# Attention and experts in one pipeline: another table of which side job runs at which step

### What is the reference?

```python
xn = layernorm(x)                                  # x: 16 batches, 512 tokens, 128 features
q, k, v = split_heads(xn @ qkv_w.T)                # 16 heads of 8
scores = alpha * tanh(q @ k.T / beta)              # per head, 512 x 512, causal
soft, hexc = tanh(xn @ hex_w.T), tanh(xn @ q6_w.T) # 6 codes each
scores += lam * (soft @ soft.T) / 2
scores += scale * einsum('bid,hde,bje->bhij', hexc, Mh, hexc) / 6
out = softmax(causal(scores)) @ v
attn = out @ out_w.T
e = argmax(xn @ Wr.T + br)                         # one of 8 experts for each token
ffn = relu(xn @ W1[e].T + b1[e]) @ W2[e].T + b2[e] # 128 -> 512 -> 128
x + attn + ffn
```

### Which lines change?

The operand of the values' matmul becomes 9 columns wide instead of 32, and its clearing goes. The codes' operand becomes 128 columns wide, padded with zeros. At step 3 `mixed` comes before `turn_outputs`. v goes from step 5 to step 4, q from step 4 to step 9. The expert jobs change steps and banks, and the queue of DMA issues follows: x is loaded at the head of the batch, q is stored and loaded later.

```diff
-        hexT = sb("hexT", [P, 64])
+        hexT = sb("hexT", [P, P])
-        V1 = [sb(f"V1_{i}", [P, TT, H, HP]) for i in range(2)]
+        V1 = [sb(f"V1_{i}", [P, TT, H, HD + 1]) for i in range(2)]
...
-ATTN_JOBS = [(0, "p", "k"), (0, "m", "codes"), (3, "m", "mixed"), (4, "p", "q"), (5, "m", "v")]
+ATTN_JOBS = [(0, "p", "k"), (0, "m", "codes"), (3, "m", "mixed"), (4, "m", "v"), (9, "p", "q")]
...
-F_JOBS = [(1, "m", "fxA"), (4, "m", "h0A"), (5, "p", "h1A"), (9, "p", "h2A"), (9, "m", "y0A"), (10, "p", "y1A"), (10, "m", "y2A"),
-          (11, "m", "fxB"), (13, "m", "h0B"), (14, "p", "h1B"), (14, "m", "h2B"), (15, "p", "y0B"), (18, "m", "y1B"), (19, "m", "y2B")]
+F_JOBS = [(1, "m", "fxA"), (4, "p", "h0A"), (5, "p", "h1A"), (9, "m", "h2A"), (10, "p", "y0A"), (10, "m", "y1A"), (13, "m", "y2A"),
+          (11, "m", "fxB"), (14, "p", "h0B"), (14, "m", "h1B"), (15, "p", "h2B"), (15, "m", "y0B"), (18, "m", "y1B"), (19, "m", "y2B")]
...
-                            m = mm(pv[j * HP:(j + 1) * HP, qs:T], V1[b % 2][:, kt, q * QH + j, :],
+                            m = mm(pv[j * HP:j * HP + HD + 1, qs:T], V1[b % 2][:, kt, q * QH + j, :],
...
-                    m = mm(ps[0:64], hexT[:], xTr[pn][:], start=True, stop=True)
+                    m = mm(ps[:], hexT[:], xTr[pn][:], start=True, stop=True)
...
-                    if c == 3:
-                        turn_outputs(Q - 1)
                 for name in jobs_at(b, i, "m"):
-                    job(b, name)
+                    if name == "mixed":
+                        job(b, name)
+                if Q > 0 and c == 3:
+                    turn_outputs(Q - 1)
+                for name in jobs_at(b, i, "m"):
+                    if name != "mixed":
+                        job(b, name)
...
             def load_x(b):
+                for name in ("q", "v") if b >= 2 else ():
+                    bank, n = TURN[b - 3, name]
+                    sp.wait_ge(full[bank], n + 1)
                 sp.dma_start(xTr[b % 2][:], xt_d[b]).then_inc(xt_in[b % 2], 16)
...
             for b in range(B):
                 kind, bn = kind_of(b), b + 1
+                if b + 2 < B:
+                    load_x(b + 2)
...
                     load_w1(k + 1, 0)
-                    store_q(bn)
                     load_a(bn)
                     load_w1(k + 1, 1)
+                    store_q(bn)
+                    load_w1(k + 1, 2)
+                    load_w2(k + 1, 0)
                     load_q(bn)
-                    bank, n = TURN[b, "v"]
-                    sp.wait_ge(full[bank], n + 1)
-                    load_x(b + 2)
-                    load_w1(k + 1, 2)
-                    for i in range(FG):
-                        load_w2(k + 1, i)
+                    load_w2(k + 1, 1)
+                    load_w2(k + 1, 2)
```

More of the change, by code:

```diff
@@ L310, in _ @@
             for i in range(2):
-                link(nc.gpsimd.memset(V1[i][:], 0.0))
                 link(nc.gpsimd.memset(V1[i][:, :, :, HD:HD + 1], 1.0))
@@ L419, in _ @@
             v.tensor_copy(woT[:], pv[:, 0:D]).then_inc(small_out, 1)
-            v.tensor_copy(hexT[:], pv[:, D:D + 64])
+            link(v.memset(hexT[:, 64:P], 0.0))
+            v.tensor_copy(hexT[:, 0:64], pv[:, D:D + 64])
             v.tensor_copy(wrT[:], pv[:, 192:192 + E]).then_inc(small_out, 1)
@@ L1360, in _ @@
                     store_expert(b, 2)
+                    load_a(bn)
+                    store_expert(b, 3)
                     store_q(bn)
-                    load_a(bn)
+                    store_expert(b, 4)
                     load_q(bn)
-                    bank, n = TURN[b, "v"]
-                    sp.wait_ge(full[bank], n + 1)
-                    load_x(b + 2)
-                    for i in range(3, E):
+                    for i in range(5, E):
                         store_expert(b, i)
```

### What does the profiler show before the change?

The page is one execution under the profiler, slowest core; times in us unless marked ns, Lnnn a source line. Parts: engine busy times, 40 slices in busy tenths (PEclk is TensorE's granted clock), DMA queues, the critical chain, the costliest instruction groups (busy, mean ns, idle before and its releaser), DMA issues.

```text
span 908.2 us, 18471 instructions
## 1 busy us (share of the span) xinstructions
PE 730.6 (80%) x6293; PEld 415.4 (46%) x6294; DVE 484.2 (53%) x1304; ACT 660.9 (73%) x679; POOL 306.0 (34%) x353
## 2 busy tenths in 40 slices
PE   0378446677789898989898989898989989897766
PEld 0267112233255555546464646464646454553222
DVE  2763686485364636374646464645555555544252
ACT  0112037767679798989898988888897989799893
POOL 9000007767524242324232323233333323232231
PEclk9999999898799999999999999999999999999797
DMA  8733539567476767667676858585858494918082
GB/s 220 246 128 116 135 102 253 190 199 202 143 175 183 186 184 179 187 185 192 176 205 171 210 148 219 140 227 143 225 144 231 129 252 118 240 44 194 17 248 73
DMA packets 107584, 157.98 MB, mean 174 GB/s; under 512 B 13406, under 2 KB 74744, under 8 KB 104952
## 3 DMA queue, kind: packets, MB, share of 16 engines
q1 hardware_dynamic: 99464, 140.87, 58.5%
q0 software_dynamic: 4352, 8.95, 2.9%
q10 hardware_dynamic: 3664, 6.87, 2.2%
HBM read 106.85 MB, written 48.75 MB: 171 GB/s over the span
## 4 chain that ended last, share of the span: by engine, by line
PE 46%; DVE 14%; ACT 10%; issue 2%; POOL 1%; DMA 0%; ACTq 0%; POOLq 0%; DVEq 0%
PE pv L703 14%; PE raw L653 8%; ACT S L869 7%; DVE oT L991 4%; PE pv L728 4%; PE misc L790 4%; ACT raw L860 3%; PE pv L783 3%; DVE hid L979 3%; PE misc L783 2%; PE misc L733 2%; PE raw L642 2%; DVE rest L918 2%; PE misc L768 2%; DVE partsA L927 1%
## 5 line engine op out<-in xcount | busy, mean ns | idle before, releaser
L869 ACT ACTIVATE S<-raw,par 128x1024 f32<-128x1024 f32 x320 | 356.0, 1113 | 120.5 <-PE raw L653 117.7
L860 ACT ACTIVATE raw<-raw 128x1024 f32<-128x1024 f32 x320 | 326.2, 1020 | 33.3 <-PE raw L642 33.3
L653 PE MATMUL raw<-QS,LK 63*128 63x512 bf16 (+3 forms) x1024 | 199.5, 306 | 38.8 <-ACT S L869 37.0
L642 PE MATMUL raw<-QS,RK 64*128 64x512 bf16 (+3 forms) x1024 | 200.0, 307 | 13.3 <-DMA RK<-k_parts 13.3
L703 PE MATMUL pv<-S,V 128*32 128x512 f32 (+3 forms) x2048 | 180.2, 473 | 20.5 <-DVE hid L979 8.7
L1160 POOL TENSOR_SCALAR_AFFINE_SELECT S<-S 128x512 f32<-128x512 f32 x64 | 40.7, 636 | 352.0 <-ACT S L869 351.9
L653 PEld LDWEIGHTS raw<-QS,LK 63*128 63x128 f16 x1024 | 72.4, 95 | 163.3 <-ACT S L869 99.5
L991 DVE COPY oT<-pv 128x512 f32<-128x512 f32 x64 | 44.3, 692 | 147.3 <-PE pv L703 147.3
L703 PEld LDWEIGHTS pv<-S,V 128*32 128x32 f32 x2048 | 54.0, 114 | 81.2 <-issue 65.3
L1185 POOL DMA_INDIRECT y_by_token<-ysb,idt x72 | 69.5, 965 | 64.3 <-DVE ysb L986 47.4
L642 PEld LDWEIGHTS raw<-QS,RK 64*128 64x128 bf16 x1024 | 74.3, 96 | 21.8 <-DMA RK<-k_parts 14.2
(11 more groups left out here) (199 smaller groups left out, 894.8 us busy)
## 6 DMA issues: line engine op xcount, KB each, us to landing
w<-w_transposed_b SPq DMA_DIRECT2D x72, 320.0 KB, 5.0
w<-w_transposed_b SPq DMA_DIRECT2D x72, 258.0 KB, 3.0
QS<-q_parts SPq DMA_DIRECT2D x48, 256.0 KB, 8.4
RK<-k_parts SPq DMA_DIRECT2D x48, 256.0 KB, 4.3
QS<-a_parts SPq DMA_DIRECT2D x16, 480.0 KB, 5.6
QS<-ah_parts SPq DMA_DIRECT2D x16, 480.0 KB, 8.1
q_parts<-partsQ SPq DMA_DIRECT2D x16, 384.0 KB, 3.7
k_parts<-partsK SPq DMA_DIRECT2D x16, 384.0 KB
```

The costliest lines, as they stand in the source:

```text
L642: m = mm(raw[n % NBUF][:, col:col + T - qs], RK[b % 2][:, h, kt * P:(kt + 1) * P], QS[b % 2][0:RK_ROWS, h, qs:T], start=col // T not in ba ...
L653: yield mm(raw[n % NBUF][:, col:col + T - qs], LK[b % 2][LIN0:ROWS, kt * P:(kt + 1) * P], QS[b % 2][LIN0:ROWS, h, qs:T], start=False, stop ...
L860: nc.scalar.activation(x, x, ACT.Tanh).then_inc(t_done, 1)
L869: nc.scalar.activation(S[:, Q % 2, c, :], raw[n % NBUF][:], ACT.Exp, scale=par[:, 0:1]).then_inc(e_done, 1)
```

### How long did it take before?

| what | before |
|---|---|
| median of the timed runs | 910.23 us |
| the profiled execution's own time | 910.08 us |
| its span in the trace | 908.2 us |
| TensorE busy (PE) | 730.6 us, 80% |
| ScalarE busy (ACT) | 660.9 us, 73% |
| VectorE busy (DVE) | 484.2 us, 53% |
| GpSimd busy (POOL) | 306.0 us, 34% |
| DMA | 157.98 MB, mean 174 GB/s |
| tanh (L860), exp (L869) | 320 each, 1020 and 1113 ns |
| values (L703), matmul | 180.2 us busy in 2048 records |

### What was predicted before the run?

ScalarE was taken to set the pace in steps without side jobs, TensorE in those with one or two. From 910.2 us, 3 us for the batches and 1 us for the operand came off, giving 906 us, range 897 to 912.

### Did it help?

About level: a run takes 0.42% less time than it did.

The changed kernel takes 906.86 us (median of 6 runs, 904.82 to 907.45) against 909.39 us (median of 6) for the kernel before in the same comparison. The ratio is 0.9958 with a 95% interval of 0.9943 to 0.9973: 0.42% faster, about 3.8 us (the two medians as they stand differ by 2.5 us). The profiled execution has a span of 905.5 us against 908.2.

The account below looks back on a forecast made before the run.

Parts of the forecast that it names:

- faster as the likeliest case: Whole kernel: faster by over 0.3% had chance 0.56, within 0.3% 0.28, slower by over 0.3% 0.16.
- What bounds the kernel: Batches with experts: ScalarE sets the pace in steps without side jobs, TensorE in those with one or two.
- Steps 4 to 6 start the values about 1 us earlier: Steps 4 to 6, followed step by step: the values of step 6 start about 1 us earlier per batch.
- the waits would not vanish: Steps 4 to 6: h1A now waits for h0A's four VectorE operations, 1.13 us in the timeline.
- Mixed ahead of the turned outputs fills an oT wait: Mixed ahead of the turned outputs fills one oT wait in four, 0.27 us.
- mixed's split start some 0.3 us later: Mixed's split on VectorE starts some 0.3 us later since it follows the turned outputs.
- 0.7 to 0.8 us comes back at step 15: Step 15 gets a second job; about 0.7 to 0.8 us comes back as a wait at the exp after it.
- one of two jobs in step 9: q lands on step 9, which stays at two jobs.
- Net 0.2 to 0.3 us in each of twelve batches: Batches with experts: net gain 0.2 to 0.3 us in each of twelve, 3 us.
- The operands, 1 us in all: The narrower operand shortens 2048 small weight loads that mostly run under matmuls; 1 us gained in all.
- the net gain holds in each of the twelve batches: The net gain of 0.2 to 0.3 us was counted for each of twelve batches with experts.
- The way to slower, q's rows late in `QS`: q's store and loads must reach `QS` by step 18; late by 1 us in each batch gives about 920 us.

### Why was the prediction right in its total, and where its steps missed?

The forecast was 906 us with faster as the likeliest case; 906.86 us was measured, 0.42% faster. The main cause of the gain is the new step table: with q's projection gone from step 4 to step 9, VectorE's split of q no longer stands in front of TensorE in steps 4 to 6. Steps 3 to 6 (a step is counted from the end of one exp to the end of the next) became 1.16 us shorter in a batch with experts, steps 10 and 15 gave three quarters of that back, and 0.44 us a batch remained, of which 0.30 are the table's and 0.13 the operands'. What the forecast did not have is that this gain was nearly all lost again in the profiled execution: in three of the eleven batches 3 to 13 TensorE's clock fell to half and took 1.5 us away. Eleven times 0.44 is 4.8 us; 4.5 us went to these three, and 0.3 us was left. The rest of the 2.7 us by which the two profiled spans differ is in batch 14 (1.9 us) and batch 15 (0.45 us); the stretches ahead of batch 3 cancel.

The two parts of the change don't add up in the timed runs. With the step table alone (both operands as before) the kernel took 911.25 us, ratio 1.0004 (0.9985 to 1.0023), so no gain that the times show; with the operands alone 909.07 us, ratio 0.9986. The table's gain shows in timed runs only when TensorE's waits are filled as well: 908.18 us, ratio 0.9975 (0.9958 to 0.9991). That it is q's move within the table that shortens the batch is read from the waits and was not run by itself. Point by point:

- **What bounds the kernel.** The forecast said that ScalarE sets the pace in steps without side jobs and TensorE in heavy ones. The light steps (16, 17, 19) take 1.94 us before and after, those with two jobs 2.4 to 4.0 us. That held; with one job it depends, since step 15 with its one job took 1.94 us before as well.
- **Steps 4 to 6 start the values about 1 us earlier.** Counted from the end of step 2's exp, the matmuls of the values of step 6 start after 9.58 us in place of 10.73, so 1.15 us earlier. It was also right that the waits would not vanish: TensorE waits 12.6 us for h0A's VectorE operations in place of 15.1 us for q's split, and the values of step 6 wait 10.6 in place of 8.7 us.
- **Mixed ahead of the turned outputs fills an oT wait** (TensorE waits there for VectorE's copy of the weighted values). It does, but with the old order (turned outputs, then mixed) put back the batch took 46.54 us instead of 46.57, so this has no worth of its own. The forecast also had mixed's split start some 0.3 us later for it. It doesn't: counted as above, the split starts after 2.85 us in the kernel before, 2.79 in the changed one and 2.83 with the old order. It gets the bank sooner and waits for VectorE's work on the turned outputs instead, so the jobs behind it come neither sooner nor later.
- **0.7 to 0.8 us comes back at step 15.** Measured 0.58 us there (1.94 to 2.52 us), and 0.29 us at step 10, which the forecast had left out: it counted q as one of two jobs in step 9, but its split on VectorE moves along. In step 10, y0A's weight load waits 0.36 us for q's split, and y1A's starts only when VectorE has finished h2A behind that split; this is read from the timeline. Together 0.87 us.
- **Net 0.2 to 0.3 us in each of twelve batches.** With the table alone a batch in which the clock did not fall took 46.71 us against 47.01: 0.30 us, the size that was forecast.
- **The operands, 1 us in all.** With the operands alone a batch took 46.88 us: 0.13 us, or 1.6 us over twelve batches, and that kernel took 909.07 us, ratio 0.9986 (0.9971 to 1.0001). By the batches the term was undersized a little; the times can't tell 1 from 1.6 us. The Trainium skill, "TensorE: Matmul & The Clock Gate", section "LDWEIGHTS (loading the stationary operand)", makes the time of a weight load proportional to its columns; by its formula 23 columns less are an estimated 19 ns. The trace agrees with that difference within 4 ns (114 against 91 ns), but not with the proportion: the formula gives an estimated 27 and 8 ns for the two loads, and what was measured decides.
- **The step that failed: the net gain holds in each of the twelve batches.** It doesn't. In one batch in four, step 6 of the profiled kernel took 1.5 us longer because TensorE ran at 1.2 GHz for 3.4 us. Over batches 3 to 13 the kernel after took 516.85 us and the kernel before 517.16. That the waits let the clock fall is shown in the profiles: TensorE waits 1.05 us in step 5 and 0.88 us in step 6, and with useless matmuls in these two waits, and nothing else changed, every one of these batches took 46.57 or 46.58 us and the clock stayed at 2.4 GHz. The kernel took 905.18 us. With the table alone the same filling took the time from 911.25 to 908.18 us. In all, the clock fell in 7 of 33 such batches with the waits and in none of 22 with the waits filled. The 9-column operand is not the reason: alone it left the clock up in all of these batches, and with the 32-column one the table alone showed the falls as well.
- **What covered for it.** The forecast summed over twelve batches with experts only. Batch 14, which has none, went from 43.85 to 41.98 us. Some 0.7 us of that come from its steps 0 to 14, where q no longer holds up step 6 (3.23 to 1.97 us) but step 4 grew by 1.16 us. The other 1.2 us are in steps 15 to 17, where the clock stood at half for 6.8 us in the kernel before and for 3.4 us in the kernel after. All seven profiles have such a stretch there: of 6.8 us in the three with the wide operand, of 3.4 us in three of the four with the narrow one and of 6.8 us in the fourth. With one profile each, it is not shown that the change has a part in it. Batches 0 to 2 took 1.9 us less in this pair of profiles and the time up to the first exp 1.9 us more; over all seven profiles these two stretches vary by 3.2 and by 1.9 us, so neither is read as an effect of the change. The total came out near the forecast partly by luck: a loss and a gain that it did not have offset each other in part.
- **The way to slower, q's rows late in `QS`.** It did not happen. q's parts were stored at 412.7 us and loaded from 415.7 us, in step 11, and no wait of TensorE on these loads is among those listed from 250 to 830 us.

What stays open: how many such stretches a timed run has. Each kernel was profiled once, and only the timed medians, 1.7 and 3.1 us apart with and without the filling, speak for the other runs. Also open is what about the waits matters: the two waits of the kernel before (1.26 and 0.72 us) add up to 1.98 us and those of the kernel after to 1.93, but 2.7 us lie between the former and 1.7 between the latter. That this nearness lets the clock fall is argued and not shown; no run moved the waits apart or filled one of them only. Last, the table alone is 4.4 us slower than the changed kernel, and 0.14 us a batch explain less than 2 us of it. In the profiles, which differ by 3.7 us, 2.6 us are in batch 14 (44.59 against 41.98). In both profiles with the table and the wide operand the clock fell near 820 us, in the middle of that batch, and in none of the three with the table and the narrow one, though the changed kernel has the same waits there, 1.46 and 1.20 us; what decides that was not tested.

### What carries over to other kernels?

When a job is moved away from a crowded place, look at what ran between two waits of TensorE and whether any work is left between them; a wait can cost more than its own length, since it can bring down the clock of the matmuls behind it. (That nearness of the two waits did it here is argued; that the waits did it is shown.) Compare lengths batch by batch, not only their mean: a constant gain in most batches and a rare loss in some are two different causes. And filling a wait with matmuls that change nothing is a cheap way to tell whether the clock is one of them.

### What did the runs show of the hardware that was not expected?

Identical waits in identical batches had different outcomes. In the changed kernel two waits of 1.05 and 0.88 us stand in every batch with experts, and the granted clock fell to 0.50 after them in batches 4, 8 and 12 only, about 188 us apart; the kernel before, with waits of 1.26 and 0.72 us and h1A and v between them, kept 1.00 in all of these batches. Two waits that add up to 1.93 us were enough for a stretch of 3.4 us at half clock, and 1.98 us in the kernel before were not. In batch 14 waits of 1.46 and 1.20 us were followed by a fall with the table and the wide operand and by none in the changed kernel.
